# Audio tower: value fold in one piece, queries by column halves, the second residual base moved up, last roots on ScalarE, embedding weights in two steps

### Which function is being tuned?

```python
def reference(x):                       # x: (64, 125, 16) float32
    # tokens: patches of 16 rows, stride 8 -> 14 patches of 256 numbers
    y = patches(x) @ tok_W.T + tok_b    # (64, 14, 64)
    h = layernorm(y) * tok_gamma + tok_beta
    # attention over the 14 tokens of each clip, 8 heads of width 64
    n = layernorm(h)
    q, k, v = n @ Wq, n @ Wk, n @ Wv
    att = sigmoid((q . k) * 8.0)
    h = h + relu((att . v) @ Wo)
    # 16 experts 64 -> 128 -> 64, the best two of each token
    n = layernorm(h)
    vals, idx = top_k(n @ gate_w + gate_b, 2)
    moe = sum over the two of softmax(vals) * (relu(n @ w1[e] + b1[e]) @ w2[e] + b2[e])
    return h + layernorm(n + moe) * ffn_gamma + ffn_beta
```

### What does the change do?

- The embedding weights `wf` were one product of `tokw` with the scaled and the centred columns together, after DVE had scaled them. Now the centred columns are a product of their own, ahead of the scaled ones, and both are copied apart.
- `fold_values` runs in one piece, and the copies of its result and one group of squares stand in another place.
- `queries` gives each half of the columns (two tiles) two banks of its own, each with two of the four pairs, and the copies `move_t` follow by column halves. The scores of the first two tiles wait for the first two copies alone. `features_first(3)` now uses bank 7 and stands behind the sigmoids.
- In half 1 the second group of masks stands behind the first scores, the base of the residual goes ahead of the gate logits, and `project(1)` ahead of `layer1(0)`; the gates of half 0 stand ahead of `move_o(1)` on DVE and ahead of `hidden(0)` on ACT. Banks are dealt out anew.
- The inverse roots of the last two groups were a power on POOL. Now ACT takes the square root and DVE the reciprocal; ACT has a root of one element after step 11. The first half's final work (`collect(0)`, moments, `finish(0)`) stands earlier.

The diff, cut to its core:

```diff
 
         FINAL = [tiles(0), range(TH, TH + TH // 2), range(TH + TH // 2, NT)]
         ROOTS = [(0, GROUPS[0]), (0, GROUPS[1]), (1, GROUPS[0]), (1, GROUPS[1]), (0, GROUPS[2]), (0, GROUPS[3]),
-                 (1, GROUPS[2]), (1, GROUPS[3]), (2, tiles(0)), (2, tiles(1)), (3, FINAL[0]), (3, FINAL[1]),
-                 (3, FINAL[2])]
+                 (1, GROUPS[2]), (1, GROUPS[3]), (2, tiles(0)), (2, tiles(1)), (3, FINAL[0])]
...
-        SHIFT2_BANK, SHIFT_BANK, WF_BANK = 7, 4, (5, 6)
+        SHIFT2_BANK, SHIFT_BANK, WF_BANK, WFC_BANK = 7, 4, (5, 6), (2, 3)
         FOLD_BANK = ((5, 6), (7, 4))
-        X_BANK = (5, 6, 5, 0)
+        X_BANK = (5, 6, 5, 7)
         T_BANK = ((0, 1, 2, 3), (5, 6, 7, 4))
         S_BANK = (((7, 4),), ((5, 6), (7, 4)))
         Y_BANK = ((0, 1, 2, 3), (5, 6, 0, 1))
         O_BANK = ((0, 1), (5, 0))
-        H_BANK = ((2, 3), (6, 1))
-        Z_BANK = ((4, 2), (3, 5))
-        OUT_BANK = (0, 6, 1)
+        H_BANK = (2, 3)
+        Z_BANK = ((6, 1), (4, 5))
+        OUT_BANK = (0, 2, 3)
         SPARE = 7
-        FINAL_BANK = (SPARE, 4, 2)
...
+        def queried(h, part_at, par):
+            return tT[:, h, par:HP:2, part_at * N // 2:(part_at + 1) * N // 2]
...
-                if h == 1 and p == 2:
+                if h == 1 and p == 1:
                     inverse_root(3, FINAL[0])
-            inverse_root(3, FINAL[1])
-            inverse_root(3, FINAL[2])
...
+            def final_root(n):
+                act.wait_ge(act_sq, SQUARES.index((3, FINAL[n])) + 1)
+                at = slice(FINAL[n][0], FINAL[n][-1] + 1)
+                nc.scalar.activation(root[:, at], var[0:T, 3, at], ACT.Sqrt).then_inc(act_root, 1)
...
+            def move_t(h, part_at):
+                act.wait_ge(pe_t, 2 * (2 * h + part_at) + 1)
+                nc.scalar.copy(queried(h, part_at, 0), bank[T_BANK[h][2 * part_at]][:, 0:N].rearrange(
+                    "p (a n) -> p a n", a=2)).then_inc(act_t, 1)
...
+            nc.scalar.copy(wf[:, 1, 0:D + 1], bank[WF_BANK[1]][:, 0:D + 1]).then_inc(act_wf, 1)
...
+            first_squares(3)
             move_xff(0)
-            first_squares(3)
-            act.wait_ge(pe_fold_vo, 2)
+            act.wait_ge(pe_fold_vo, 1)
             nc.scalar.copy(m_w[:, :, 0, :], bank[FOLD_BANK[1][0]][:, 0:HP * D].rearrange("p (h n) -> p h n", n=D)
                            ).then_inc(act_m, 1)
+            move_t(0, 0)
             second_squares(2)
-            move_t(0, 0)
+            move_t(0, 1)
             second_squares(3)
-            move_t(0, 2)
...
+            gate_shares(0)
             hidden(0)
-            gate_shares(0)
             move_o(1)
...
-            final_squares(1)
-            final_squares(2)
+                if k == 11:
+                    nc.scalar.activation(warm[:, :], idle[:, 0:1], ACT.Sqrt)
+            for n in (1, 2):
+                final_squares(n)
+                final_root(n)
...
+            def move_t(h, part_at):
+                dve.wait_ge(pe_t, 2 * (2 * h + part_at) + 2)
+                nc.vector.tensor_copy(queried(h, part_at, 1), bank[T_BANK[h][2 * part_at + 1]][:, 0:N].rearrange(
+                    "p (a n) -> p a n", a=2)).then_inc(dve_t, 1)
...
+            def final_inverse(n):
+                at = slice(FINAL[n][0], FINAL[n][-1] + 1)
+                dve.wait_ge(act_root, n)
+                link(nc.vector.reciprocal(rstd[0:T, 3, at], root[:, at]))
...
+            for c in range(2):
+                dve.wait_ge(pe_wfc, c + 1)
+                nc.vector.tensor_copy(wf[:, c, D + 1:], bank[WFC_BANK[c]][:, 0:D + 1]).then_inc(dve_wf, 1)
             dve.wait_ge(pe_wf, 1)
-            nc.vector.tensor_copy(wf[:, 0, :], bank[WF_BANK[0]][:, 0:WIDE]).then_inc(dve_wf, 1)
+            nc.vector.tensor_copy(wf[:, 0, 0:D + 1], bank[WF_BANK[0]][:, 0:D + 1]).then_inc(dve_wf, 1)
...
+            dve.wait_ge(pe_fold_vo, 1)
+            nc.vector.tensor_copy(m_w[:, :, 1, :], bank[FOLD_BANK[1][1]][:, 0:HP * D].rearrange("p (h n) -> p h n", n=D)
+                                  ).then_inc(dve_m, 1)
             move_xff(1)
             second_centred(2)
+            move_t(0, 0)
             second_centred(3)
-            dve.wait_ge(pe_fold_vo, 2)
-            nc.vector.tensor_copy(m_w[:, :, 1, :], bank[FOLD_BANK[1][1]][:, 0:HP * D].rearrange("p (h n) -> p h n", n=D)
-                                  ).then_inc(dve_m, 1)
             move_t(0, 1)
-            move_t(0, 3)
...
+            move_t(1, 0)
             move_xff(3)
-            move_t(1, 1)
             move_y(0, 2)
             move_y(0, 3)
-            move_t(1, 3)
+            move_t(1, 1)
...
-            move_o(1)
             gates_pick(0)
             gates_end(0)
+            move_o(1)
...
-                if k == 10:
+                if k == 9:
                     final_moments(0)
                     final_scaled(0)
-                if k == 12:
-                    finish(0, FINAL[0][:-1])
+                if k == 10:
+                    dve.wait_ge(pool_rstd, root_made(3, FINAL[0]))
+                    finish(0)
...
-            finish(0, FINAL[0][-1:])
             for n in (1, 2):
                 dve.wait_ge(act_sq, SQUARES.index((3, FINAL[n])) + 1)
                 final_scaled(n)
-            finish(1, FINAL[1])
-            finish(2, FINAL[2])
+                final_inverse(n)
+                finish(n)
...
-                for p in ps:
+            def fold_values():
+                pe.wait_ge(ld_vo, 16)
+                for p in range(HP):
...
-                    last = mm(bank[T_BANK[h][p]][:, part_at * n:(part_at + 1) * n],
+                    last = mm(bank[T_BANK[h][2 * part_at + p % 2]][:, p // 2 * n:(p // 2 + 1) * n],
                               a_w[r, p // 2, :, :].rearrange("k i n -> k (i n)"),
                               xff[r, h, rows_at:rows_at + 2 * ROW].rearrange("k (b s) -> k b s", s=SLOT)[:, :, 0:P],
                               start=True, stop=True)
-                    if part_at == 1:
+                    if p >= 2:
...
-            keep_warm(6, 7)
-            pe.wait_ge(dve_scaled, 1)
+            keep_warm(4, 7)
+            pe.wait_ge(ld_norm, 16)
             pe.wait_ge(ld_tokw, 16)
             for c in range(2):
                 r = slice(c * D, (c + 1) * D)
-                mm(bank[WF_BANK[c]][:, 0:WIDE], tokw[r, :], centre_scale[r, :], start=True,
+                mm(bank[WFC_BANK[c]][:, 0:D + 1], tokw[r, :], centre_scale[r, D + 1:], start=True,
+                   stop=True).then_inc(pe_wfc, 1)
+            keep_warm(1, 7)
+            pe.wait_ge(dve_scaled, 1)
+            for c in range(2):
+                r = slice(c * D, (c + 1) * D)
+                mm(bank[WF_BANK[c]][:, 0:D + 1], tokw[r, :], centre_scale[r, 0:D + 1], start=True,
                    stop=True).then_inc(pe_wf, 1)
             mm(bank[SHIFT_BANK][:, 0:WIDE], tokb.broadcast_to([D, ROW]), centre_scale[0:D, :], start=True,
                stop=True).then_inc(pe_shift, 1)
-            pe.wait_ge(dve_wf, 1)
+            pe.wait_ge(dve_wf, 3)
...
-            pe.wait_ge(ld_vo, 16)
             pe.wait_ge(dve_shift, 1)
             pe.wait_ge(dve_shift2, 1)
-            fold_values(range(0, HP // 2))
+            fold_values()
             pe.wait_ge(ld_const, 16)
             pe.wait_ge(act_a, 1)
             features_first(0)
-            fold_values(range(HP // 2, HP))
             pe.wait_ge(dve_a, 1)
             features_first(1)
             pe.wait_ge(dve_y, 4)
             pe.wait_ge(act_xff, 1)
-            queries(0, range(HP), 0)
+            queries(0, 0)
             pe.wait_ge(dve_xff, 1)
-            queries(0, range(HP), 1)
+            queries(0, 1)
...
+            pe.wait_ge(act_t, 1)
+            pe.wait_ge(dve_t, 1)
+            scores(0, range(0, TH // 2))
+            features_first(2)
             pe.wait_ge(act_t, 2)
             pe.wait_ge(dve_t, 2)
-            scores(0, range(0, TH // 2))
-            features_first(2)
             scores(0, range(TH // 2, TH))
+            pe.wait_ge(act_xff, 2)
+            queries(1, 0)
+            pe.wait_ge(act_sig, 2)
             features_first(3)
-            pe.wait_ge(act_xff, 2)
-            queries(1, (0, 1), 0)
+            attend(0)
             pe.wait_ge(dve_xff, 2)
-            queries(1, (0, 1), 1)
-            attend(0)
-            queries(1, (2, 3), 0)
-            queries(1, (2, 3), 1)
+            queries(1, 1)
...
             pe.wait_ge(act_t, 4)
             pe.wait_ge(dve_t, 4)
+            scores(1, range(0, TH // 2))
             masks(1, 1)
-            scores(1, range(TH))
+            scores(1, range(TH // 2, TH))
             attend(1)
             features_first2(0)
+            pe.wait_ge(dve_h1b, 2)
+            residual_base(1)
             pe.wait_ge(ld_gw, 16)
             gate_logits(0)
             pe.wait_ge(ld_w1, 16)
-            pe.wait_ge(dve_h1b, 2)
+            project(1)
             layer1(0)
-            project(1)
```

(67 more changed lines are left out.)

### Where does the old version spend its time?

One profiled execution on the slowest core, in us unless ns is written; L12 is line 12 of the kernel. 1 busy time (PEld: TensorE's weight loads), 2 busy tenths in 40 slices (PEclk: granted clock), 3 DMA queues, 4 the chain that ended last, 5 costly groups with the idle time before them and its releaser, 6 DMA issues.

```text
span 67.9 us, 1764 instructions
## 1 busy us (share of the span) xinstructions
PE 60.3 (89%) x648; PEld 33.3 (49%) x648; DVE 37.6 (55%) x135; ACT 36.5 (54%) x115; POOL 26.2 (39%) x33
## 2 busy tenths in 40 slices
PE   4999997969999986999999999999999999996600
PEld 1279985826559753696245234424242633334500
DVE  0232575983481429938260892704752497899460
ACT  0451686565580487174669379293939257570600
POOL 2000666470000050000500009780899998945440
PEclk9999999999999999999999999999999999999995
DMA  0998980000000000000002699930259992000112
GB/s 0 253 287 279 401 351 17 0 10 5 0 0 10 5 10 0 0 0 0 21 5 93 190 285 226 224 80 0 85 194 278 228 249 56 0 0 0 38 39 58
DMA packets 3965, 6.76 MB, mean 99 GB/s; under 512 B 1491, under 2 KB 2806, under 8 KB 3958
## 3 DMA queue, kind: packets, MB, share of 16 engines
q1 hardware_dynamic: 3142, 5.91, 31.2%
q10 hardware_dynamic: 816, 0.74, 3.9%
HBM read 6.37 MB, written 0.29 MB: 98 GB/s over the span
## 4 chain that ended last, share of the span: by engine, by line
PE 66%; DVE 11%; ACT 7%; POOL 7%; issue 4%; POOLq 1%; DVEq 0%
PE bank L782 18%; PE bank L791 15%; PE bank L735 5%; ACT junk L268 4%; PE bank L648 4%; POOL acc L249 3%; PE bank L723 3%; POOL rstd L236 3%; PE bank L807 3%; PE bank L708 3%; DVE res L552 3%; PE bank L765 2%; PE bank L682 2%; DVE part L530 2%; DVE ysb L470 2%
## 5 line engine op out<-in xcount | busy, mean ns | idle before, releaser
L346 ACT ACTIVATE h1e<-bank,rows 128x448 f32<-128x448 f32 x32 | 17.9, 634 | 9.2 <-PE bank L782 9.2
L236 POOL TENSOR_TENSOR rstd<-var,mhalf 128x2 f32<-128x2 f32 (+2 forms) x13 | 10.0, 770 | 27.3 <-DVE var L449 16.7
L249 POOL TENSOR_TENSOR acc<-acc,part 128x448 f32<-128x448 f32 x12 | 13.6, 1136 | 4.5 <-DVE part L530 3.5
L782 PE MATMUL bank<-xs,w_sb 64*128 64x448 f32 x64 | 15.1, 568 | 0.0
L530 DVE SCALAR_TENSOR_TENSOR part<-bank,rows,gbc 128x448 f32<-128x448 f32 (+1 forms) x15 | 9.4, 648 | 7.9 <-PE bank L791 4.7
L791 PE MATMUL bank<-h1e,w_sb 128*64 128x448 f32 x60 | 13.3, 554 | 0.0
L782 PEld LDWEIGHTS bank<-xs,w_sb 64*128 64x128 f32 x64 | 5.6, 186 | 6.7 <-issue 6.6
L791 PEld LDWEIGHTS bank<-h1e,w_sb 128*64 128x64 f32 x60 | 3.5, 135 | 7.7 <-ACT h1e L346 5.1
L245 POOL TENSOR_TENSOR acc<-acc,xs 64x448 f32<-64x448 f32 x2 | 2.3, 1130 | 6.8 <-DVE acc L530 6.8
L268 ACT ACTIVATE junk<-bank 112x65 f32<-112x65 f32 x8 | 1.7, 221 | 4.6 <-PE bank L807 2.8
L657 PE MATMUL bank<-wf,xT 128*128 128x130 f32 x32 | 4.1, 281 | 0.1
(11 more groups left out here) (92 smaller groups left out, 79.1 us busy)
## 6 DMA issues: line engine op xcount, KB each, us to landing
gbc<-gates_dram SPq DMA_DIRECT2D x4, 448.0 KB, 6.4
w_sb<-in_w_dram SPq DMA_DIRECT2D x2, 512.0 KB, 6.4
gbc<-gates_dram SPq DMA_DIRECT2D x8, 112.0 KB, 3.0
gbc<-gates_dram SPq DMA_DIRECT2D x4, 224.0 KB, 3.9
vo_w<-in_vo_dram SPq DMA_DIRECT2D x1, 384.0 KB, 5.8
xT<-in_x_dram SPq DMA_DIRECT2D x1, 260.0 KB, 4.9
qk_w<-in_qk_dram ACTq DMA_DIRECT2D x1, 256.0 KB, 5.0
const<-in_const_dram ACTq DMA_DIRECT2D x1, 218.0 KB, 5.9
```

What stands on the lines that cost most here:

```text
L236: nc.gpsimd.tensor_tensor(rstd[r, n, at], var[r, n, at], mhalf[r, at], ALU.pow).then_inc(pool_rstd, 1)
L249: nc.gpsimd.tensor_tensor(acc[:, h, :], acc[:, h, :], part[:, k % 3, :], ALU.add).then_inc(pool_acc, 1)
L346: nc.scalar.activation(h1e[:, k % 3, i, :], bank[Z_BANK[k % 2][i]][:, 0:N], ACT.Relu, bias=b12T[:, 2 * p + i:2 * p + i + 1]).then_inc(act_ ...
L782: mm(bank[Z_BANK[k % 2][i]][:, 0:N], w1_sb[r, p, :], xs2[r, h * N:(h + 1) * N], start=True, stop=True).then_inc(pe_z, 1)
```

### How fast was the old version?

| | before |
|---|---|
| time, median of 3 runs | 71.95 us (71.66 to 73.44) |
| time of the profiled execution | 70.0 us |
| its span | 67.9 us |
| mean granted TensorE clock | 0.985 of full speed |
| PE busy | 60.3 us (89%) |
| DVE busy | 37.6 us (55%) |
| ACT busy | 36.5 us (54%) |
| POOL busy | 26.2 us (39%) |
| chain that ended last | PE 66%, DVE 11%, ACT 7%, POOL 7%, issue 4% |

### Faster or slower?

Change in run time: +4.0%.

| | before | changed |
|---|---|---|
| time, median of 6 runs | 71.51 us (70.01 to 73.44) | 73.74 us (72.59 to 75.69) |
| ratio | | 1.040, 95% interval 1.022 to 1.058 |
| time of the profiled execution | 70.0 us | 72.98 us |
| its span | 67.9 us | 71.2 us |
| PE, DVE, ACT, POOL busy | 60.3, 37.6, 36.5, 26.2 us | 62.3, 38.3, 38.3, 24.9 us |

The forecast was 70.25 us, in 69.1 to 71.7. The ratio is that of undisturbed runs alone; the medians are of all six.

What follows compares the result with a forecast made beforehand. The prediction took TensorE's work as the bound, so its early arrival and the tail behind it counted. Gains of 0.3, 0.3, 0.2, 0.6 and 0.5 sum to 1.9 us, less about 0.2: 1.7, so 70.25 us, range 69.1 to 71.7.

Steps and rivals of the forecast that it cites:

- Embedding weights: Ahead of the experts: the product takes 0.79 us on the chain; half its columns move ahead of the scaling, gaining about 0.3.
- input loads: Deduction from the summed gains: about 0.2 us for places where input loads hold the earlier start back.
- Queries by column halves: First scores need only the first copies, starting over 1 us sooner; most is lost again at later transposes, leaving 0.3.
- Second masks under the sigmoids: In the attention ahead of the experts: the second masks, 0.29 us, go under the sigmoids, gaining 0.2.
- Around the projection of half 1: Gates go ahead of the output copy and the residual's base into an idle stretch, gaining 0.6 us.
- The last roots: In the tail: ScalarE root and VectorE reciprocal, estimated 0.4 us, replace GpSimd's power for the last group, gaining 0.5.
- a queue: In the tail: GpSimd's two powers, 0.71 and 0.74 us, run one behind the other; its removal is within the 0.5.
- The prediction's opening: From half 0's gates to the last experts the chain is TensorE at work, in an order the change hardly touches.
- The other side: ScalarE's function-set switch and waits on reordered ScalarE and VectorE work stall expert steps by 2 us: 72.3 us; slower, chance 0.04.

### Why was the prediction wrong?

**The measured outcome.** The time rose from 71.51 to 73.74 us. Three things did it. The main cause is two orders of work. First, ScalarE's output copy of half 1 stood behind two activations that waited for TensorE's first expert layer, so TensorE stood idle for 1.4 us and the gates left late. Second, the first half's final work stood earlier: its collect waited for GpSimd's sums and held up second layers behind it. Third, the embedding weights in two steps started the embedding 0.6 us later, and in no trace with them were TensorE's first products fast. From the projection of half 0 to the end the kernel before took 47.7 us and the changed one 49.16; with the final work put back 48.37; with the output copy early as well 46.87. So the two orders cost 2.3 us and hid a gain of 0.8 (46.87 against 47.7). The third is worth about 0.8 us of the median, by a loose estimate from single runs' spans. Less the gain of 0.8 the three make 2.3 us, against 2.2 measured. With all three undone the rest of the change runs in 68.81 us, a ratio of 0.980 (0.970 to 0.990).

**Embedding weights: forecast a gain of 0.3, measured a loss.** The prediction saw that half of the columns moved ahead of VectorE's scaling. It didn't add up what TensorE then had to run before the scaled product: the centred product (0.69 us, from 3.07, when its weights had landed) and a warm-up product (0.54). The scaled product began at 4.30 us, not 3.68, and the embedding at 5.46, not 4.85. This step failed in its sign. Of the 0.2 us that the prediction took off for input loads, this is the place that shows: the centred product waited 0.24 us for the transfer of its weights.

**The clock ahead of the embedding: not in the prediction.** In the profiled executions the first 16 embedding instructions took 3.59 us changed, and 2.03 before. Nearly half of the 3.3 us by which the span grew stands in these two lines, and to read them as the change's doing would be wrong: the kernel before, looked at again, had 3.80 us too, and two kernels with one-step weights had 3.80 and 3.82. Against that slow look at the kernel before, the changed kernel's span is 1.8 us longer (71.2 against 69.4), 0.31 ahead of the projection of half 0 and 1.48 behind it; the ratio of 1.040 is taken over executions of the kernel before of 70.01 and 70.46 us, about as short as its traced one with fast first products (70.0), while the medians of all six differ by 3.1%. The first products were fast in three of six traces with one-step weights and in none of five with two steps. That the fast start is rarer with two steps is what these few traces and the single runs' spans suggest; why it is stays open.

**Queries by column halves: forecast 0.3, measured 0.1.** The mechanism was right. Counted from the first query product (13.76 changed, 11.89 before) the first scores came 0.7 us sooner (2.20 us against 2.92), then the transposes of the third group waited 0.56 us for VectorE's norm, as the prediction said, and the projection of half 0 came only 0.06 us sooner. In the eleven traces it comes 8.34 or 8.35 us after the first query product with the order of the kernel before, and 8.24 to 8.28 with the new one.

**Second masks under the sigmoids: forecast 0.2, measured nothing.** Counted from the projection of half 0, the attention of half 1 ended at the same time (5.70 us against 5.66). TensorE does get to it 0.3 us sooner (4.23 against 4.52), but its second half waits for the second pair of sigmoids on ScalarE.

**Around the projection of half 1: forecast a gain of 0.6, measured a loss of 1.0.** The prediction reasoned from the order on TensorE and on VectorE. It didn't follow ScalarE's: the projection had gone ahead of the expert layer on TensorE, and on ScalarE the output copy was left behind that layer's activations. With the copy early and the final work back, the next expert layer came 0.50 us sooner than in the kernel before, so the size of the gain was near right; with the copy late it came 0.96 us later. This is the step that failed with the largest price.

**The last roots: forecast 0.5, measured 0.3.** From the last group of collects to the end it took 5.72 us before and 5.41 changed. The root took 0.20 us and the reciprocal up to 0.17, but VectorE has the scaling (0.29) between them. The forecast also counted on a queue, as if the last group's power on GpSimd had waited for the one ahead of it. It had not: that group's last sum on ScalarE ended only at 64.53 us in the kernel before, as the first power ended (64.54), and the second power (0.74 us) began at 64.58.

```profile
64.33 0.20 ACT L268 ACTIVATION_READ_ACCUMULATOR junk<-bank 112x1 f32 x1
```

So a root and a reciprocal, 0.37 us together, stand in place of one power of 0.74 us, which is near the 0.3 measured. The function table was loaded early, 1.28 us at 55.83, and delayed nothing on the chain. The Trainium skill (ScalarE: Activation LUTs, What ACT_TABLE_LOAD costs) gives about 1283 ns for such a load, and the trace agrees.

**The moved final work: counted as nothing, cost 0.8 us, and 1.1 with the copy early.** The prediction's opening said that the experts' order was hardly touched. That failed: the collect of half 0 now stood ahead of two second layers. GpSimd needs about 1.28 us for each of its sums (start to start), and four of them began only once the gates' last transfer had landed and ended at 54.43 us; the collect began at 54.56. Put back, the final work took the stretch behind the projection of half 0 from 49.16 to 48.37 us, and from 48.07 to 46.96 where the output copy was early and the weights were in one step. In four kernels with this order and quite different starts the end came 22.51, 22.52, 22.53 and 22.53 us after VectorE took up the fifth expert pair. So with this order the end follows the gates' transfers, and the early output copy was worth only what these left of it. Moved alone it was worth 0.06 us in its trace: the gates' write left 1.07 us sooner, but took 2.52 us from issue to the reads behind it, where it was 1.55 us in the changed kernel, and TensorE waited 1.6 us at the collect. With one-step weights as well, that write took 1.54 us and the stretch was 1.1 us shorter than in the changed kernel. With the final work back the copy was worth 1.50 us (48.37 to 46.87). The Trainium skill (DMA: Bandwidth & Descriptors, Latency and other measured facts) says that the wait for the write's receipt dominates a transfer's fixed cost of roughly 2 us; the traces show 1.5 to 2.5 us for this small write, but not what it consists of.

**The other side.** The prediction gave 0.04 to slower, and named a stall of the expert steps by reordered ScalarE and VectorE work or by the function table. The first half of that was close to what happened, and its chance was far too low for a change that reorders four engines at once.

### What carries over to other kernels?

When a product is moved on one engine, follow every engine whose work feeds it or stands ahead of what feeds it: a copy left in its old place behind work that waits for the moved product costs the whole detour. A step that consumes a lagging engine's sums belongs behind the independent work and not ahead of it. And when a kernel's start is short, look at several executions before a difference in its first microseconds is put down to a change, and compare stretches that begin behind it.

### What did the runs show of the hardware?

The speed of TensorE's first products was a matter of the execution. This is the table by stretches of the kernel before (PE, PEld, DVE, ACT, POOL busy with counts, granted clock, DMA share, GB/s), in its first trace:

```profile
4.80:6.90 2.10, 2.05 (x17) 1.96 (x17) 0.76 (x3) 0.34 (x3) 0.00 (x0) 1.00 0.93 280
```

and the changed kernel:

```profile
4.80:6.90 2.10, 2.10 (x11) 1.87 (x10) 0.58 (x3) 0.21 (x1) 0.00 (x0) 1.00 1.02 337
6.90:9.00 2.10, 2.10 (x12) 1.98 (x11) 0.43 (x1) 0.59 (x4) 0.19 (x1) 1.00 1.05 413
```

The granted clock reads 1.00 (2.4 GHz) in all three stretches, yet the changed kernel got through 11 and 12 matmul instructions, mostly of 130 columns, where the kernel before got through 17. The later 16 of the same kind took 2.06 us in the changed kernel. A spacing of 3.80 us for 16 in slow starts against 1.99 for the same 16 shapes later in the same execution (another look at the kernel before) is a ratio of 1.9, near that of the clock's two levels, 1.2 and 2.4 GHz; so the column doesn't show the lower level ahead of the first rise, and the durations must be read instead. The clock records in the traces fit this. Laid beside the instructions so that the mean granted clock comes out (an estimate), the first record of 1.00 stands at about 4.5 us in the first trace of the kernel before, at 8.7 in the changed kernel, and at 13.6 in the one kernel whose 32 embedding products were all slow. Loads in flight alone don't explain it: in one look at the kernel before, DMA moved 415 GB/s from 6.9 to 9.0 us with the products at full speed. The Trainium skill (TensorE: Matmul & The Clock Gate, Part 1) says that the default is 1.2 GHz, that activity releases it, and that the number of slow first matmuls differs from run to run; the traces agree, with the fast rate reached ahead of the embedding in three executions, behind its first 16 instructions in others, and behind all 32 in one.
